# Probabilities turned as 64-row by 128-column tiles, and the order of self attention's TensorE work

### Which function is being tuned?

```python
# self attention, T = 64, 16 heads of 8
logits = jnp.einsum('bihd,bjhd->bhij', q, k) * scale + SLOPES[None, :, None, None] * rel[None, None, :, :]
attn = jax.nn.softmax(jnp.where(causal[None, None, :, :], logits, -jnp.inf), axis=-1)
out = jnp.einsum('bhij,bjhd->bihd', attn, v).reshape(Bc, Tc, Dc) @ Wout
...
# cross attention, 16 heads of 64
scores = jnp.einsum('bhqd,bhkd->bhqk', qh, kh) / jnp.sqrt(jnp.asarray(HK, qh.dtype))
attn = jax.nn.softmax(scores, axis=-1)
out = jnp.einsum('bhqk,bhkd->bhqd', attn, vh)
...
x = _layernorm(x + _L0_attn_ref(x, ...))
x = _layernorm(x + _L0_xattn_ref(x, ctx, ctx, ...))
x = _layernorm(x + _L0_ffn_ref(x, ...))
```

### What does the change do?

Each 128x128 transpose becomes two, one for each batch: 64 rows by 128 columns of the probabilities, against a 64x64 part of the identity, the two on different rows of the array. Batch 0 goes to the first of the two PSUM banks and batch 1 to the second, 64 columns each; both banks are done after the 16th transpose, and in cross attention one signal tells it in place of two. Both of ScalarE's copies wait for that; the layout of the turned probabilities becomes [batch, pair of heads, query]. In self attention the step of TensorE is put in another order: output projection, scores, products with v, turning, and only then the key projection.

```diff
@@ -165,7 +165,7 @@
             for j in range(8):
                 for side, b in ((0, 0), (1, 1), (1, 0), (0, 1)):
                     r = slice(T * side, T * side + T)
-                    ins = nc.tensor.matmul(summed[T * b:T * b + T, side ^ b, j, :], pt[r, P * j + T * b:P * j + T * b + T],
+                    ins = nc.tensor.matmul(summed[T * b:T * b + T, side ^ b, j, :], pt[r, 512 * b + T * j:512 * b + T * j + T],
                                            v[r, i % 4, 8 * b + j, :], start=True, stop=True)
             ins.then_inc(s["av"], 1)
 
@@ -215,26 +215,27 @@
 
         def turn_prob(i):
             pe.wait_ge(s["logit"], min(i + 2, PAIRS))
+            if i >= 1:
+                pe.wait_ge(s["pt"], 2 * i)
             for half in range(2):
                 pe.wait_ge(s["prob"], 2 * i + half + 1)
-                if i >= 1:
-                    pe.wait_ge(s["pt"], 2 * i - 1 + half)
-                for j in range(4):
-                    n = 4 * half + j
-                    ins = nc.tensor.transpose(ps[:, half, P * j:P * j + P], prob[:, i % 2, P * n:P * n + P], ident[:, :])
+                for j in range(4 * half, 4 * half + 4):
+                    for b in range(2):
+                        r = slice(T * b, T * b + T)
+                        ins = nc.tensor.transpose(ps[:, b, T * j:T * j + T], prob[r, i % 2, P * j:P * j + P], ident[r, r])
                 ins.then_inc(s["pt_ps"], 1)
 
         def step(i):
+            if exists(i - 4):
+                project_out(i - 4)
             if exists(i):
                 scores(i)
-            if exists(i - 4):
-                project_out(i - 4)
             if exists(i - 2):
                 attend(i - 2)
+            if exists(i - 1):
+                turn_prob(i - 1)
             if exists(i + 1):
                 project_keys(i + 1)
-            if exists(i - 1):
-                turn_prob(i - 1)
             if exists(i + 1):
                 project_queries(i + 1)
             if exists(i + 2):
@@ -357,7 +358,7 @@
 
         def prob_in(i):
             for half in range(2):
-                actv.wait_ge(s["pt_ps"], 2 * i + half + 1)
+                actv.wait_ge(s["pt_ps"], 2 * i + 2)
                 if i >= 1 and half == 0:
                     actv.wait_ge(s["av"], i)
                 nc.scalar.activation(pt[:, 512 * half:512 * half + 512], ps[:, half, :],
@@ -709,7 +710,7 @@
 def cross_memory(sb):
 
     m = {"qk": sb("ca_qk", [P, 2, 8, 2 * P]), "v": sb("ca_v", [P, 2, 4, 512]), "prob": sb("ca_prob", [P, 2, H * T]),
-         "pt": sb("ca_pt", [P, 8, P])}
+         "pt": sb("ca_pt", [P, 2, 8, T])}
     m.update({n: sb("ca_" + n, [P, 2 * P]) for n in ("yt", "x2t")})
     return m
 
@@ -954,12 +955,13 @@
 
             def turn_prob(i, p, to, take):
                 pe.wait_ge(s["norm"], 2 * i + p + 1)
-                for part in range(2):
-                    take(pe, "pt", 2 * p + part)
-                    for j in range(4):
-                        c = P * (4 * part + j)
-                        ins = nc.tensor.transpose(to("pt", 2 * p + part)[:, P * j:P * j + P], prob[:, p, c:c + P], ident[:, :])
-                    ins.then_inc(s["pt_ps"], 1)
+                for b in range(2):
+                    take(pe, "pt", 2 * p + b)
+                for j in range(8):
+                    for b in range(2):
+                        r_ = slice(T * b, T * b + T)
+                        ins = nc.tensor.transpose(to("pt", 2 * p + b)[:, T * j:T * j + T], prob[r_, p, P * j:P * j + P], ident[r_, r_])
+                ins.then_inc(s["pt_ps"], 1)
 
             def values(i, p, to, take):
                 pe.wait_ge(s["v"], 4 * i + 4)
@@ -970,7 +972,7 @@
                     for side, b in ((0, 0), (1, 1), (1, 0), (0, 1)):
                         r_, h2 = slice(T * side, T * side + T), side ^ b
                         ins = nc.tensor.matmul(to("av", 2 * p + b)[T * h2:T * h2 + T, T * j:T * j + T],
-                                               v[r_, i % 2, 2 * p + h2, HK * j:HK * j + HK], pt[r_, j, T * b:T * b + T],
+                                               v[r_, i % 2, 2 * p + h2, HK * j:HK * j + HK], pt[r_, b, j, :],
                                                start=True, stop=True)
                 ins.then_inc(s["av_ps"], 1)
 
@@ -1436,9 +1438,8 @@
                 nc.scalar.activation(v[:, i % 2, b, :], bank("v", b)[:, :], ACT.Copy).then_inc(s["v"], 1)
 
             def prob_in(i, n, to):
-                actv.wait_ge(s["pt_ps"], 4 * i + n + 1)
-                at = 4 * (n % 2)
-                nc.scalar.activation(pt[:, at:at + 4, :].rearrange("p j t -> p (j t)"), to("pt", n)[:, :], ACT.Copy).then_inc(s["pt"], 1)
+                actv.wait_ge(s["pt_ps"], 2 * i + n // 2 + 1)
+                nc.scalar.activation(pt[:, n % 2, :, :].rearrange("p j t -> p (j t)"), to("pt", n)[:, :], ACT.Copy).then_inc(s["pt"], 1)
 
             def values_high(i, n, to):
                 actv.wait_ge(s["av_ps"], 2 * i + n // 2 + 1)
```

### What did one profiled run look like?

One profiled execution on the slowest core, in us unless ns is written; L12 is line 12 of the kernel. 1 busy time (PEld: TensorE's weight loads), 2 busy tenths in 40 slices (PEclk: granted clock), 3 DMA queues, 4 the chain that ended last, 5 costly groups with the idle time before them and its releaser, 6 DMA issues.

```text
span 726.8 us, 25693 instructions
## 1 busy us (share of the span) xinstructions
PE 660.7 (91%) x10344; PEld 558.8 (77%) x10344; DVE 539.3 (74%) x1398; ACT 412.0 (57%) x974; POOL 321.8 (44%) x330
## 2 busy tenths in 40 slices
PE   5899999998899999999999895985989999999992
PEld 3677777787799999999999795884767777778771
DVE  6679899985788888887787888564476444587895
ACT  3567667663666666666666553543555555556651
POOL 4337665543433333331222127665105715753781
PEclk9999999999999999999999999897999999999997
DMA  8900000000400000000000001004202272322222
GB/s 255 329 8 4 3 4 3 4 3 12 117 24 23 11 24 25 24 9 10 10 10 10 2 9 45 28 30 134 57 27 64 85 199 65 97 74 60 60 69 73
DMA packets 52018, 38.10 MB, mean 52 GB/s; under 512 B 3904, under 2 KB 48448, under 8 KB 51904
## 3 DMA queue, kind: packets, MB, share of 16 engines
q1 hardware_dynamic: 47808, 28.07, 13.3%
q0 software_dynamic: 4096, 8.40, 4.0%
HBM read 19.94 MB, written 16.52 MB: 50 GB/s over the span
## 4 chain that ended last, share of the span: by engine, by line
PE 56%; DVE 14%; POOL 13%; issue 12%; ACT 2%; DMA 1%; POOLq 0%; DVEq 0%; ACTq 0%
POOL sa_prob L314 5%; PE banks L1081 5%; POOL x_sorted L529 5%; PE banks L924 4%; PE banks L972 4%; PE banks L951 4%; PE banks L925 3%; PE banks L926 3%; PE banks L961 3%; PE banks L1083 3%; PE banks L1082 3%; DVE ff_hidden L1305 2%; PE banks L1102 2%; PE banks L936 2%; PE banks L1103 2%
## 5 line engine op out<-in xcount | busy, mean ns | idle before, releaser
L1569 POOL TENSOR_TENSOR ca_prob<-ca_prob,ca_rsum 128x1024 f32<-128x1024 f32 x32 | 60.9, 1906 | 169.1 <-DVE ca_rsum L1207 169.0
L314 POOL TENSOR_TENSOR sa_prob<-sa_logit,sa_top 128x512 f32<-128x512 f32 x64 | 65.4, 1043 | 70.5 <-DVE sa_top L262 70.5
L1305 DVE TENSOR_TENSOR ff_hidden<-ff_gated,banks 128x256 f32<-128x256 f32 x110 | 46.1, 419 | 60.0 <-ACT ff_gated L1508 59.3
L1593 POOL DMA_INDIRECT ff_back<-y_sorted,rt_pos x64 | 61.8, 966 | 53.1 <-DMA y_sorted<-ff_rows 34.6
L529 POOL DMA_INDIRECT x_sorted<-act,rt_pos x64 | 61.9, 968 | 45.8 <-DVE rt_pos L513 27.1
L924 PE MATMUL banks<-ca_t_hi,ca_wqk 128*128 128x256 f32 x256 | 78.2, 305 | 3.1 <-issue 2.0
L925 PE MATMUL banks<-ca_t_hi,ca_wqk 128*128 128x256 f32 x256 | 73.5, 287 | 0.0
L926 PE MATMUL banks<-ca_t_lo,ca_wqk 128*128 128x256 f32 x256 | 73.3, 286 | 0.0
L1508 ACT ACTIVATE ff_gated<-banks 128x256 f32<-128x256 f32 x110 | 42.3, 385 | 54.2 <-PE banks L1083 53.0
L363 ACT ACTIVATE sa_pt<-banks 128x512 f32<-128x512 f32 x64 | 35.2, 595 | 47.3 <-PE banks L224 47.3
L1081 PE MATMUL banks<-w_hi,ca_t_hi 128*128 (+1 forms) x110 | 54.0, 491 | 6.0 <-DVE ff_hidden L1305 2.3
(11 more groups left out here) (202 smaller groups left out, 2005.5 us busy)
## 6 DMA issues: line engine op xcount, KB each, us to landing
ff_rows<-x_sorted SPq DMA_DIRECT2D x8, 512.0 KB, 6.6
y_sorted<-ff_rows SPq DMA_DIRECT2D x8, 512.0 KB
x_sorted<-zeros SPq DMA_DIRECT2D x1, 2752.0 KB, 13.4
x_sorted<-zeros SPq DMA_DIRECT2D x1, 2240.0 KB, 19.5
ca_cn<-in_ctx SPq DMA_DIRECT2D x16, 128.0 KB, 2.2
ca_w_raw<-in_L_ffn_We SPq DMA_DIRECT2D x16, 128.0 KB, 2.2
out<-ff_total SPq DMA_DIRECT2D x7, 256.0 KB
w<-in_L_ffn_We SPq DMA_DIRECT2D x2, 512.0 KB, 5.1
```

Of the source, the lines that this page charges most:

```text
L314: nc.gpsimd.tensor_tensor(heads(prob[:, i % 2, part]), heads(logit[:, i % 2, part]), over_keys(top[:, i % 2, hs]), ALU.subtract).then_inc( ...
L1305: nc.vector.tensor_tensor(hidden[:, n % 2, :], gated[:, n % 2, :], ps_u[n % 2][:, FF:2 * FF], ALU.mult).then_inc(f["mul"], 1)
L1569: nc.gpsimd.tensor_tensor(heads(prob[:, p, :]), heads(prob[:, p, :]), over_keys(rsum[:, p, :]), ALU.mult).then_inc(s["norm"], 1)
L1593: nc.gpsimd.indirect_dma_start(back[half][:, kth, t, :], None, h["y"], bass.IndirectOffsetOnAxis(h["pos"][:, kth, t:t + 1], 0)).then_inc(h ...
```

### How long did it take before?

| | before |
|---|---|
| time, median of 3 (us) | 728.56 (727.8 to 731.69) |
| profiled execution: time, span (us) | 728.52, 726.8 |
| TensorE matmul, weight load busy (us) | 660.7 (91%), 558.8 (77%) |
| VectorE, ScalarE, GpSimd busy (us) | 539.3 (74%), 412.0 (57%), 321.8 (44%) |
| mean granted TensorE clock | 0.971 |
| turning in self attention (L224), 256 transposes | first at 15.4, last at 164.6 us |
| turning in cross attention (L961), 256 transposes | first at 187.4, last at 513.6 us |

### What was expected?

The prediction took a loop of waits to bound self attention and a gapless TensorE to bound cross attention around the turning. Self attention +20 us and cross attention -3 us gave net +17 us: 746 us, range 733 to 758.

### Did it help?

The kernel now needs 6.6% more time.

| | after | before |
|---|---|---|
| time, median of 10 (us) | 789.16 (771.88 to 802.41) | 728.26 (727.52 to 735.34) |
| ratio to before | 1.0663, 95% interval 1.0599 to 1.0727 | |
| profiled execution: time, span (us) | 778.56, 776.8 | 728.52, 726.8 |
| mean granted TensorE clock | 0.911 | 0.971 |
| one step of self attention (us) | 5.15 at full clock, 7.54 at half clock | 4.40 |

The account below looks back on a forecast made before the run.

Parts of the forecast that it names:

- The loop of waits: Self attention: the projection ahead of the scores adds 0.63 us waiting and about 0.4 us work; scores come 1.05 us later.
- The earlier turning: Self attention: turning starts at about 2.08 us instead of 2.46; ScalarE's copies start about 0.75 us after it, instead of 0.64.
- The sum for a step: Self attention: +1.05 for the projection, -0.38 for the earlier turning, +0.11 for the later copies, making +0.78 us a step.
- Cross attention: TensorE without gaps around the turning: 0.87 us becomes 0.6 plus two tile-size changes at about 0.1; 32 turnings give -3 us.
- 31 steps at about 0.65 make +20 us: Self attention total: early steps, longer than 4.40 us on average, may hide part of the +0.78 us a step.
- no engine is full where the change acts: Self attention: a loop of waits, not a full engine, was said to close each step of 4.40 us.

### Why was the prediction wrong: the loop was right, the clock was missing?

The change does two things: it turns the probabilities with pairs of 64-row transposes, and in self attention it puts the output projection ahead of the scores. The second is the main cause of the loss. With the projection alone put back behind the scores the kernel took 723.2 and 722.9 us in two of four executions, 0.993 of the time before; with the projection alone moved ahead, in the kernel before, it took 791.1 us, 1.087. The other two executions with the projection put back took 759.7 and 772.1 us at mean clocks of 0.902 and 0.889, so the place of the projection is not the only thing that can bring the clock down; what did it there is not known.

- *The loop of waits* was read rightly. The prediction said that the projection would join the loop that closes each step of self attention, since it needs a late copy of ScalarE, and that this costs 1.05 us. From the end of the copies to the next scores it was 0.22 us before and is 1.24 now: 1.02.
- *The earlier turning* was right too: forecast at 2.08 us behind the scores, with ScalarE's copies 0.75 us later; measured 2.07 and 0.75.
- *The sum for a step*, 0.78 us, was measured as 0.75 (5.15 for 4.40 us), and +20 us for self attention as +19.4, in the kernel whose waits on TensorE were filled with idle transposes (last bias add at 176.34 for 156.94). That this comes so close is in part luck: at the sixth bias add, ahead of the filling, that kernel was 1.6 us quicker than the changed kernel (39.68 for 41.28; 36.08 before), for no reason that the runs show.
- *Cross attention*, forecast as a shorter time that counts in full, 0.1 us for each turning and 3 us in all, with about 0.1 us for each change of tile size, a price that no row gave. The price was near: 0.09 us at the entry and 0.05 at the exit. The distance over one turning and its neighbours was 1.23 us (304.83 to 306.06) and is 1.14 (335.42 to 336.56). But little of it reaches the step: a step of two turnings, where the pace is even, took 19.55 us and takes 19.52, some 0.5 us in 16 steps (estimate) and not 3. The kernel with the new turning in cross attention alone took 728.2 us, no different from the 727.6 of the kernel before beside it.
- *The step that failed* is "31 steps at about 0.65 make +20 us": it priced every step at the full clock of 2.4 GHz. The prediction's opening, that no engine is full where the change acts, hid this: in the kernel before TensorE was busy for 19.54 of 20 us there, 98%. The longer loop leaves TensorE's matmuls standing for 0.34 and 0.73 us in each step; at about 85 us the granted clock fell to half (1.2 GHz), and since the loop runs through TensorE's work, a step went from 5.15 to 7.54 us, or to 6.75 to 7.09 where the clock rose and fell within it. The range (733 to 758) had no term for it, and it held the kernel in which the clock was kept up (753.2 us).

The bill of the 50 us between the profiled spans (776.8 and 726.8): the longer loop +19.4; the clock in self attention +26.2 (last bias add at 202.51, against 176.34 with the waits filled; 1.6 us of it stood already at the sixth bias add, ahead of the filling); the stretch up to the first turning of cross attention +6.3 (36.7 us at a clock of 0.72, for 30.4 at 0.94; with the waits filled it took 30.0 us at 0.94, so this too is clock); from there to the last turning -2.1, of which the new turning accounts for some 0.5 and the rest is not explained; the rest +0.2.

That the clock fell because TensorE stood, in the changed kernel and in the one with only the projection moved, is shown by the filling. The changed kernel's order of work, with seven more transposes in each step that compute nothing wanted, took 1.034 times as long as the kernel before instead of 1.066. The kernel with only the projection moved, filled likewise, took 752.7 us instead of 791.1. The 64-row transposes are not needed for it: the kernel with only the projection moved has none, and had its clock at 0.75. Whether they can bring it down too is open. The Trainium skill, in the page "TensorE: Matmul & The Clock Gate", section "A second HAM failure mode: psum-queue depth-cycling", describes a kernel whose TensorE pauses briefly and often between groups of matmuls, and whose clock swings for it; this case's traces agree, with pauses of 0.43 and 0.60 us in each step of 6.83 us at a mean clock of 0.75.

Still open: at which moment the clock falls. The changed kernel ran eight steps of 5.15 us at full clock, with pauses of 0.34 and 0.73 us in each, before the fall at about 85 us, right behind a longer wait of 1.12 us for VectorE's bias add; the kernel with only the projection moved had one step at full clock, up to 37 us, and none after it. In the profiled execution with the projection put back, the clock was at 0.50 from 154 to 162 us, behind the last scores of self attention, with TensorE busy all the while; its last pause before that, 0.35 us, ended at 152.0 us. No run separated what sets it off from what keeps it down.

The sign in the profile before: the two costs could be had from one look. TensorE was near full, and its clock was already at 0.92 and 0.93 in the stretches 40 to 60 and 60 to 80 us, in each of which one step was longer than 4.40 (7.60 and 5.94 us). A change that adds waits to a stage like that should be given a second price, at half clock.

### What carries over to other kernels?

Before moving a small operation ahead of a large one "to put like with like", ask for its operand's time: here a projection of 0.4 us, whose operand comes from the last copies of another engine, set the start of every step when it stood first, and cost nothing when it stood behind. When a change makes a nearly full TensorE wait inside a closed loop, price the loop twice, at full and at half clock, and let the range hold both. As a test (not as a remedy) fill its waits with transposes nobody reads: what comes back was clock, what stays is in the main the loop.

### What did the runs show of the hardware?

- In a kernel with pauses of 0.34 and 0.73 us in each step of 5.15 us the granted clock went to half behind one pause of 1.12 us, came back in a part of the steps, and stood at half for four steps running (7.54 to 7.55 us each); filling the pauses with seven 128x128 transposes of about 0.11 us each held it at 1.00 through most of self attention (0.91 in the stretch of 80 to 100 us).
- The same kernel can run at different clocks from one execution to the next: with the projection put back, 723 us at a mean of 0.97 twice, and 760 and 772 us at 0.90 and 0.89.
- A clock at half does not show as a lower busy share: TensorE was busy for 18.22 of 20 us at 0.50, against 16.30 at 1.00 in the same kernel, for 291 instructions in place of 448.
- Sixteen transposes of 64 rows by 128 columns, two at a time, took 0.64 us from start to the next group's start, where eight of 128x128 took 0.87; the entry and the exit cost 0.09 and 0.05 us more. The Trainium skill, "TensorEngine Tiling (Array Packing)", section "Key Properties", says that tiles work in parallel and that a change of the tiling mode drains the engine; the trace fits both, with 0.08 us for a pair of the small transposes against 0.11 for one of 128x128, and with the 0.09 and 0.05 us.
